# A delta-rule scan on one core: folding the state-query products twice on GpSimd, and writing the values on ScalarE

### What does this kernel compute?

```python
def step(S, inp):
    q_t, k_t, v_t, beta_t = inp
    retrieval = jnp.einsum('bhij,bhj->bhi', S, k_t)
    S = S + jnp.einsum('bhi,bhj->bhij', beta_t * (v_t - retrieval), k_t)
    o_t = jnp.einsum('bhij,bhj->bhi', S, q_t)
    return (S, o_t)
_, out_t = lax.scan(step, S0, (q, k, v, beta))      # 165 steps, 32 sequences, 16 heads, D = 16
...
h = h + _L1_attn_ref(_layernorm(h), ...)            # x + scan_out @ w_out + b_out
h = h + _L1_ffn_ref(_layernorm(h), ...)             # 8 experts, the best one by the router
```

### What does the change do?

The 512 half sums of a step are written to a single buffer `half`, and a new stage `quarters` adds its two halves into `fold`, which now has 256 values a step. `reduce` sums four planes instead of eight. `times_q` waits for the half sums of the step before instead of the fold. The stage `value` moves from GpSimd to ScalarE. The orders of the stages on all four engines are changed to go with it. The rest rows of the bias get a buffer of their own.

```diff
-        fold = [sb(f"fold{n}", [128, 4, HD * DH // 2]) for n in range(2)]
+        fold = [sb(f"fold{n}", [128, 4, HD * DH // 4]) for n in range(2)]
+        half = sb("half", [128, HD * DH // 2])
+        biasr = [sb(f"biasr{n}", [3, NB]) for n in range(2)]
...
             @stage
             def times_q(c, t):
                 if t < steps_of(c):
-                    wait(pool, s_fold, c.of(CH, t - 1))
+                    wait(pool, s_half, c.of(CH, t - 1))
...
             def halves(c, t):
                 if t < steps_of(c):
                     n = t // OB
-                    wait(pool, s_red, c.of(NOB, n - 1))
+                    wait(pool, s_fold, c.of(CH, t))
                     pool.sem_inc(s_turn, 1)
                     pool.wait_ge(s_mq, c.of(CH, t + 1))
                     pool.sem_inc(s_turn, 1)
                     x = mq[t % 2][:].rearrange("p (r j) -> p r j", j=DH)
-                    out = fold[(c.par + n) % 2][:, t % OB, :].rearrange("p (j r) -> p r j", r=HD)
-                    V.tensor_tensor(out, x[:, :, 0:DH // 2], x[:, :, DH // 2:], ALU.add).then_inc(s_fold, 1)
+                    out = half[:].rearrange("p (j r) -> p r j", r=HD)
+                    V.tensor_tensor(out, x[:, :, 0:DH // 2], x[:, :, DH // 2:], ALU.add).then_inc(s_half, 1)
+
+            @stage
+            def quarters(c, t):
+                if t < steps_of(c):
+                    n = t // OB
+                    wait(pool, s_red, c.of(NOB, n - 1))
+                    pool.sem_inc(s_turn, 1)
+                    pool.wait_ge(s_half, c.of(CH, t + 1))
+                    pool.sem_inc(s_turn, 1)
+                    V.tensor_tensor(fold[(c.par + n) % 2][:, t % OB, :], half[:, 0:HD * DH // 4], half[:, HD * DH // 4:], ALU.add).then_inc(s_fold, 1)
...
-                for j in range(DH // 2):
-                    last = V.matmul(po[:, 0:C], ident[:], x[:, :, j, :], start=j == 0, stop=j == DH // 2 - 1)
+                for j in range(DH // 4):
+                    last = V.matmul(po[:, 0:C], ident[:], x[:, :, j, :], start=j == 0, stop=j == DH // 4 - 1)
...
+            @stage
+            def value(c, t):                                 # ScalarE; the stage of the same name leaves GpSimd
+                if t < steps_of(c):
+                    if t == 0:
+                        act.wait_ge(s_dl[c.par], c.half(16 * HG, 16 * HG))
+                    wait(act, s_rk, c.of(CH, t - 1))
+                    V.activation(mk[t % 2][:, :, DH:DH + 1], D[c.par][:, t, 2 * HD:3 * HD].unsqueeze(2), ACT.Copy, scale=-1.0).then_inc(s_vin, 1)
```

More of the change, by code:

```diff
@@ L1498, in phase_delta @@
         mq = [sb(f"mq{n}", [128, HD * DH]) for n in range(2)]
-        fold = [sb(f"fold{n}", [128, 4, HD * DH // 2]) for n in range(2)]
+        fold = [sb(f"fold{n}", [128, 4, HD * DH // 4]) for n in range(2)]
+        half = sb("half", [128, HD * DH // 2])
+        biasr = [sb(f"biasr{n}", [3, NB]) for n in range(2)]
         xw = [sb(f"xw{n}", [128, E8, C]) for n in range(2)]
-        brest = [fold[n][0:3].rearrange("p t n -> p (t n)")[:, 0:NB] for n in range(2)]
+        brest = [biasr[n][:] for n in range(2)]
         bias = xw[0][0:3].rearrange("p e n -> p (e n)")[:, 0:NB]
@@ L1540, in phase_delta @@
         s_h3, s_st3, s_rs3, s_ddn, s_dtt, s_dte = (sem(n) for n in ("h3_ready", "stats3", "rstd3", "d_ready", "dt_done", "dt_evac"))
-        s_ia = sem("k_inv_chain")
+        s_ia, s_half = sem("k_inv_chain"), sem("halves_ready")
         s_lg, s_lge, s_ls, s_ex, s_wm = sem("logits"), sem("logits_evac"), sem("logits_less_max"), sem("exps"), sem("expert_weights")
@@ L1765, in body @@
                 times_q(c, 0)
-                value(c, 2)
                 halves(c, 0)
                 times_q(c, 1)
-                value(c, 3)
+                quarters(c, 0)
                 halves(c, 1)
-                value(c, 4)
+                quarters(c, 1)
                 times_q(c, 2)
                 halves(c, 2)
+                quarters(c, 2)
                 times_q(c, 3)
                 halves(c, 3)
-                value(c, 5)
+                quarters(c, 3)
                 times_q(c, 4)
-                value(c, 6)
-                value(c, 7)
                 halves(c, 4)
+                quarters(c, 4)
+                add_base(p)
                 times_q(c, 5)
@@ L1783, in body @@
                 times_q(c, 6)
-                value(c, 8)
-                add_base(p)
+                rstd3(p)
+                quarters(c, 5)
                 halves(c, 6)
-                value(c, 9)
                 times_q(c, 7)
-                value(c, 10)
+                quarters(c, 6)
                 halves(c, 7)
-                rstd3(p)
+                quarters(c, 7)
                 times_q(c, 8)
-                value(c, 11)
                 halves(c, 8)
                 times_q(c, 9)
+                quarters(c, 8)
                 halves(c, 9)
+                quarters(c, 9)
+                times_q(c, 10)
                 beta_sum(n1)
-                times_q(c, 10)
-                value(n1, 0)
+                rstd1(n2)
                 halves(c, 10)
                 times_q(c, 11)
-                value(n1, 1)
+                quarters(c, 10)
                 halves(c, 11)
-                rstd1(n2)
+                quarters(c, 11)
             schedule(pool, body)
@@ L1943, in body @@
                 project(n1, 0)
+                turn_norm(n1, 2)
                 turn_o(p, 0)
-                turn_norm(n1, 2)
                 project(n1, 1)
@@ L1948, in body @@
                 project_out(p, 0)
+                turn_o(p, 2)
                 project(n1, 2)
-                turn_o(p, 2)
                 project_out(p, 1)
+                project_out(p, 2)
+                reduce(c, 0)
                 turn_weights(r)
@@ L1954, in body @@
                 turn_pair(r, 0, 1)
-                reduce(c, 0)
-                project_out(p, 2)
                 turn_pair(r, 0, 2)
+                multiply_pair(r, 0, 0)
                 turn_pair(r, 0, 3)
-                multiply_pair(r, 0, 0)
                 multiply_pair(r, 0, 1)
@@ L1962, in body @@
                 multiply_pair(r, 0, 2)
+                turn_pair(r, 1, 1)
                 multiply_pair(r, 0, 3)
-                turn_pair(r, 1, 1)
                 turn_pair(r, 1, 2)
+                turn_d(p, 0)
                 multiply_pair(r, 1, 0)
-                turn_d(p, 0)
                 turn_pair(r, 1, 3)
+                reduce(c, 1)
                 multiply_pair(r, 1, 1)
-                reduce(c, 1)
+                turn_d(p, 1)
                 multiply_pair(r, 1, 2)
                 turn_pair(r, 2, 0)
-                turn_d(p, 1)
+                multiply_pair(r, 1, 3)
                 turn_pair(r, 2, 1)
-                multiply_pair(r, 1, 3)
+                logits(p, 0)
                 turn_d(p, 2)
-                logits(p, 0)
                 multiply_pair(r, 2, 0)
+                turn_pair(r, 2, 2)
                 logits(p, 1)
-                turn_pair(r, 2, 2)
                 multiply_pair(r, 2, 1)
@@ L2131, in body @@
                 norm_row(n1, 1)
+                value(c, 2)
+                norm_row(n1, 2)
+                normed(n1, 0)
                 reduced(p, 2)
-                normed(n1, 0)
                 normed(n1, 1)
-                norm_row(n1, 2)
                 exps(r)
+                value(c, 3)
+                value(c, 4)
                 projected(n1, 0)
+                turned_o(p, 0)
+                value(c, 5)
                 normed(n1, 2)
-                turned_o(p, 0)
                 projected(n1, 1)
+                turned_o(p, 1)
@@ L2141, in body @@
+                turned_o(p, 2)
                 projected_out(p, 0)
-                turned_o(p, 1)
+                projected(n1, 2)
+                value(c, 6)
+                projected_out(p, 1)
+                value(c, 7)
+                projected_out(p, 2)
                 weigh_tile(r, 0)
-                projected(n1, 2)
+                reduced(c, 0)
                 turned_weights(r)
-                projected_out(p, 1)
-                turned_o(p, 2)
                 turned_pair(r, 0, 0)
+                turned_pair(r, 0, 1)
@@ L2149, in body @@
                 weigh_tile(r, 1)
-                turned_pair(r, 0, 1)
-                projected_out(p, 2)
-                weigh_tile(r, 2)
[L2153 to L2159, removed]
+                turned_pair(r, 0, 2)
+                base_row(n1, 0)
+                value(c, 8)
+                key_squares(n1)
@@ L2160, in body @@
+                turned_pair(r, 0, 3)
+                base_row(n1, 1)
+                turned_pair(r, 1, 0)
+                value(c, 9)
+                base_row(n1, 2)
+                norm_d(p, 0)
+                out_row(r, 0)
+                turned_pair(r, 1, 1)
+                weigh_tile(r, 2)
+                turned_d(p, 0)
+                value(c, 10)
+                turned_pair(r, 1, 2)
```

(25 more changed lines are left out.)

### What did one profiled run look like?

The page is one execution under the profiler, slowest core; times in us unless marked ns, Lnnn a source line. Parts: engine busy times, 40 slices in busy tenths (PEclk is TensorE's granted clock), DMA queues, the critical chain, the costliest instruction groups (busy, mean ns, idle before and its releaser), DMA issues. The chain is left out here.

```text
span 2445.8 us, 27650 instructions
## 1 busy us (share of the span) xinstructions
PE 1994.5 (82%) x8174; PEld 1365.3 (56%) x8174; DVE 1675.4 (69%) x2312; ACT 1104.9 (45%) x2168; POOL 927.2 (38%) x790
## 2 busy tenths in 40 slices
PE   6799999999951399999923449899798898988788
PEld 3466666666630366766611236666566565666566
DVE  2788888888726532210016999999999999999800
ACT  1578778787730122222112225545355453555333
POOL 0000000000000133243124787777777777777700
PEclk7899999999985599999967679999899998999889
DMA  3000000000011022232133122222122221222000
GB/s 134 13 13 25 25 13 25 12 25 12 23 27 71 11 61 65 57 99 69 13 98 87 43 48 62 76 77 77 33 59 69 76 75 43 66 50 69 20 20 10
DMA packets 103608, 119.27 MB, mean 49 GB/s; under 512 B 34903, under 2 KB 93351, under 8 KB 101210
## 3 DMA queue, kind: packets, MB, share of 16 engines
q1 hardware_dynamic: 86534, 101.93, 14.6%
q0 software_dynamic: 11520, 10.85, 2.6%
q10 hardware_dynamic: 5460, 5.41, 0.7%
HBM read 68.60 MB, written 49.52 MB: 48 GB/s over the span
## 5 line engine op out<-in xcount | busy, mean ns | idle before, releaser
L1734 POOL TENSOR_TENSOR d_mq<-d_state,d_qkvb 128x1024 f32<-128x1024 f32 x165 | 389.4, 2360 | 199.1 <-DVE d_state L2259 198.0
L1921 PE MATMUL d_py<-d_wex,d_xt 128*128 128x256 f32 x1344 | 333.2, 397 | 6.7 <-ACT d_xt L2108 6.7
L1921 PEld LDWEIGHTS d_py<-d_wex,d_xt 128*128 128x128 f32 x1344 | 255.5, 198 | 57.3 <-ACT d_xt L2108 13.4
L343 POOL COPY h<-imgs 128x148 f32 (+1 forms) x16 | 6.3, 400 | 603.9 <-DVE xh L909 585.5
L2259 DVE TENSOR_TENSOR d_state<-d_state,d_outer 128x1024 f32<-128x1024 f32 x165 | 228.1, 1382 | 5.5
L1746 POOL TENSOR_TENSOR d_fold<-d_mq 128x512 f32<-128x512 f32 x165 | 222.8, 1350 | 10.3 <-POOL d_mq L1734 7.7
L2249 DVE TENSOR_REDUCE d_pk<-d_mk 128x64 f32<-128x1088 f32 x165 | 213.6, 1295 | 14.1
L2247 DVE TENSOR_TENSOR d_mk<-d_state,d_pk 128x1024 f32<-128x1024 f32 x165 | 201.2, 1219 | 9.6 <-ACT d_qkvb L2051 4.8
L2252 DVE TENSOR_TENSOR d_outer<-d_u,d_pk 128x1024 f32<-128x1024 f32 x165 | 201.3, 1220 | 5.7
L1934 PE MATMUL d_po<-d_fold,d_ident 128*128 128x256 f32 x672 | 163.2, 399 | 45.0 <-POOL d_fold L1746 45.0
L1823 PE MATMUL d_pj<-d_wqkvb,d_nt 128*128 128x512 f32 x336 | 186.6, 682 | 0.0
(11 more groups left out here) (283 smaller groups left out, 3715.4 us busy)
## 6 DMA issues: line engine op xcount, KB each, us to landing
proj_rows<-d_pr SPq DMA_DIRECT2D x42, 512.0 KB, 2.6
d_qkvb<-proj_rows SPq DMA_DIRECT2D x56, 384.0 KB, 6.4
e_w<-in_w SPq DMA_DIRECT2D x8, 1028.0 KB
e_w<-in_w SPq DMA_DIRECT2D x8, 1024.0 KB
d_h<-acc_rows SPq DMA_DIRECT2D x42, 128.0 KB
o_rows<-d_o SPq DMA_DIRECT2D x56, 96.0 KB, 2.1
d_otm<-o_rows SPq DMA_DIRECT2D x42, 128.0 KB, 2.1
out_dram<-d_outb ACTq DMA_DIRECT2D x41, 128.0 KB
```

Source lines behind the costliest of these rows:

```text
L1734: V.tensor_tensor(heads(mq[t % 2][:]), heads(S[:]), along_i(D[c.par][:, t, 0:HD]), ALU.mult).then_inc(s_mq, 1)
L1921: last = V.matmul(py[:, 0:C], xt[q % 2][:, n // CT, c, :], wex[:, c, e * C:(e + 1) * C], start=False, stop=q == NQ - 1 and n == 2 * CT - 1)
```

### How fast was the old version?

| | |
|---|---|
| time, median of 3 runs | 2445.03 us (2443.84 to 2447.84) |
| span of the profiled execution | 2445.8 us |
| busy over the span | PE 82%, VectorE 69%, ScalarE 45%, GpSimd 38% |
| delta stage | from about 1250 us to the end, steps from 1310 to 2318 us |
| busy from 1900 to 1972 us (72 us) | PE 65.04, VectorE 67.89, ScalarE 35.66, GpSimd 55.12 us |
| granted TensorE clock there | 0.93 |
| one period of 12 steps in the steady part | 74.6 us (the same update at 1885.64 and at 1960.27 us) |
| VectorE's other operations of a step | 1.22 (times key), 1.29 (reduce), 0.22, 1.22 us (outer) |
| GpSimd's write of a value | 0.42 us |

### Did it help?

New time over old: 1.0103, so slower.

The changed kernel takes 2471.53 us against 2444.44 us: ratio 1.0103, 95% interval 1.0087 to 1.0119. It is 1.0% slower.

What follows compares the result with a forecast made beforehand. The prediction took VectorE to bound the delta stage, with GpSimd's additions and its state update excluding each other. Net 3 us over 14 periods, 42 us, less 4 at the end, made plus 38 us: 2483 us, range 2445 to 2530.

Steps and rivals of the forecast that it cites:

- the loss of a period: Delta stage: updates lengthened or held up cost 3.3 to 4.4 us a period, net about 3 us over 14 periods, 42 us.
- what is given back: Delta stage: 1 us a period of the 1.9 that updates already lose, since the 0.42 us value writes leave GpSimd.
- the shorter end: End of the kernel: the two last sums, 3.47 us each in the chain of waits, are halved, saving about 4 us.
- VectorE sets the pace: Delta stage: VectorE is busy 67.9 of 72 us, TensorE only follows, so halving its sums gives nothing inside the stage.
- a GpSimd addition and VectorE's update exclude each other: Delta stage: an update begun 0.44 us before an addition ended took 1.53 us instead of 1.22, the fold 2.26 instead of 1.27.
- The length of the second addition: GpSimd, delta stage: 0.73 us for 256 elements, estimated from 1.27 us for 512 and 1.81 for 768.
- An ordinary step longer by 0.55 us: Delta stage: the second addition lengthens the update by about 0.55 us or delays a later one, in six to eight steps of twelve.
- The sum, +38 us: Whole kernel: 42 us lost over 14 periods less 4 us at the end, giving 2483 us.
- A value written late by ScalarE: ScalarE, in order behind TensorE, may deliver a value late; nothing added, but the range widened upward.
- The strongest rival: Second additions fall into VectorE's other work, halving the lengthening of updates; with the shorter end about 2428 us; chance of faster 0.2.

### Why was the prediction right?

**The cause in one sentence.** On GpSimd a second addition of 0.73 us was put into a gap between two state updates that the product and the first addition already filled to 4.0 of 4.23 us, and because a GpSimd addition and VectorE's update, both reading two operands from SBUF, hold each other up, the updates were lengthened or delayed: the addition costs 42 us (ratio 1.0174 between the changed kernel at 2471.5 us and the same kernel with the second addition taken back at 2431.4 us, each measured against the kernel before), the values' move to ScalarE and the new orders together give back 16, and the whole change is 27 us slower (2471.5 against 2444.4 us).

What the prediction had right is the direction, and the mechanism behind it. Three of its terms are another matter: the loss of a period was too large, what is given back was put down to the value writes alone, and the shorter end came true for another reason.

**That VectorE sets the pace and TensorE's saving is worth nothing inside the stage.** Right. The sums went from 672 to 336 matmuls, and the scan became 32.3 us longer; TensorE's waits for the folds rose from 45 to 122 us.

**That a GpSimd addition and VectorE's update exclude each other.** Right, and shown by experiment. With the update's second operand taken from PSUM (another state is computed so) its mean fell from 1.434 to 1.216 us, the first addition's from 1.628 to 1.273, and the changed kernel took 2417.6 us, the kernel before with the same edit 2419.3, and in neither did an update wait for a product: without the exclusion the second addition is free. The Trainium skill's page "SBUF — State Buffer" states, in the section "Who interferes with whom", that a VectorE instruction with two SBUF inputs contends with a GpSimd instruction that reads SBUF, and that one with at most one SBUF input, outside the 2-port perf modes, does not; and in the section "SBUF: two separate sides" that whichever starts first holds the ports for its whole instruction. The traces agree for GpSimd's large additions: an update that began 0.06 us behind the second addition took 1.75 us, and one with one operand in PSUM, at the same distance, 1.22. For operations of few values they don't: with 1.20 us left of a GpSimd operation on 6 values, both operands in SBUF, an update took 1.22 us.

**The length of the second addition, estimated at 0.73 us.** It measured 0.725 us in the median. Cut to 16 values (0.22 us) it left only 7 of the 42 us of loss: length is what counts.

**An ordinary step longer by 0.55 us, six to eight of twelve, less 1 us given back, net 3 us a period.** The single step was right: 1.75 and 1.76 us for 1.22, or 0.53 and 0.54. So was the count, seven updates of twelve stretched or late. The net was 2.5 us in the period that was added up (a steady period went from 74.5 to 77.2 us in the mean): the losses are unequal (0.90 + 0.54 + 0.53 + 0.51 + 0.23 of stretching, 1.16 + 0.28 + 0.28 of waiting, 4.4 us, where 1.9 were lost before). Multiplying 3 us by 14 periods was also too much: the scan has 13 full ones and 9 steps, and its first twelve steps grew by 0.5 us only. It grew by 32.3 us and not by 42.

**That 1 us a period comes back because the value writes leave GpSimd.** Only part of the reason. Of the 26.3 us by which updates were lengthened before, 18.7 came from the sum of the beta terms, a GpSimd addition of 768 values, which ran into one update a period and made it 2.6 to 2.7 us long. It was the new order that moved this sum away: with the new orders, one addition and the values still on GpSimd, it lengthened no update, though the first additions then cost as much and the kernel took 2449.7 us.

**The end shorter by 4 us.** It measured 3.9 us, but that is luck. The new orders with all matmuls of the sums kept (the kernel with one addition and the values on GpSimd) also took 125.1 us from the last update to the end, the changed kernel 124.8, the kernel before 128.7. Halving the sums alone, in the old order, gave 126.6. And the stretch behind the last sum varied by 5 us between runs (97.1 to 97.9 us at a mean granted clock of 0.86, 102.2 to 102.7 at 0.82), more than the whole term.

**The sum, +38 us.** Measured +27. The direction and the mechanism held; the term for the periods was too large by about 10 us.

**A value written late by ScalarE.** It did not happen: in the changed kernel's trace VectorE never waits for ScalarE's write of a value. Under the new orders the move rather pays: with one addition, the values on ScalarE gave 2431.4 us, the same kernel with the values back on GpSimd 2449.7.

**The strongest rival, that the second additions fall into VectorE's other work.** It failed: 31 of the 165 updates began while a second addition was running, 15 us of lengthening. GpSimd can't defer these additions for long either: the update of a step waits for the product of the step before, and products stand behind deferred additions in GpSimd's order. Where GpSimd had fallen behind, around the sum of the beta terms, the update waited 1.16 us for a product.

### What carries over to other kernels?

Where VectorE's operation reads two operands from SBUF, add its length to GpSimd's chain and GpSimd's additions to VectorE's: what counts is not GpSimd's 55 us of busy time in 72, but whether its chain fits between two such operations. Work taken from an engine that only follows (here half of TensorE's sums) pays for nothing that is added to this chain, while 0.42 us taken off it twelve times a period did pay, with the orders changed to suit. Look first for a long GpSimd addition that stands right ahead of the blocking operation: one such a period made most of what was lost before the change. One operand in PSUM for the blocking operation removed the conflict; here that was measured with other data only (28 us of 2447 in the kernel before), and whether the outer product finds room in PSUM was not tried.

### What did the runs show of the hardware?

- VectorE's update and a long GpSimd addition, two SBUF operands each, hold each other up, less a short overlap that is free. In the kernel before and the changed one, 125 updates began with 0.19 to 1.66 us of an addition left, and each was lengthened by 0.13 to 0.15 us less than that; with up to 0.11 us left the update took 1.22 us. The other way round it is the same: a first addition that began 0.81 us before an update ended took 1.95 us for 1.27, 0.13 less.
- GpSimd operations of few values don't lengthen the update, though they overlap it: with 0.35 us left of a value write (64 values, one SBUF operand) it took 1.24 us, with 0.49 us left of an operation on 3 values 1.21, and with 1.20 us left of one on 6 values 1.22, as in these lines of the changed kernel:

```profile
1371.79 1.35 POOL L1693 TENSOR_TENSOR d_rs<-d_rs,d_negh 128x6 f32<-128x6 f32 x1 [0.18 <-POOL d_rs L1690]
1371.94 1.22 DVE L2281 TENSOR_TENSOR d_state<-d_state,d_outer 128x1024 f32<-128x1024 f32 x1
```

- The update does hold up small GpSimd operations: the addition of 16 values took up to 1.31 us instead of 0.22 (0.97 where it began 0.90 us before an update ended).
- GpSimd's additions of two operands took 0.22, 0.725, 1.27 and 1.81 us for 16, 256, 512 and 768 values a partition: about 0.18 us and 2.1 ns a value. Halving what TensorE has to sum by folding once more is thus paid with 0.7 us a step, of which 0.18 do not shrink by this estimate, and a further 0.18 us pass between dependent operations.
